# A decoder layer: the recurrence takes over a second weight product and its mix is made block by block on GpSimd

## The chip, the cores and the metric

The kernel runs on one core of a Trainium2 chip. The metric is the device time of one execution in microseconds. The core has TensorE (matrix products into PSUM), VectorE, ScalarE and GpSimd (elementwise work; GpSimd reads and writes SBUF only), SyncE, which issues the DMA transfers, and an SBUF of 128 partitions. Each engine works through its instructions in the order in which they are written, and waits at semaphores.

## The reference

A batch of 32 sequences of 256 positions with 256 channels goes through attention with 16 query heads and one key and value head, a gated recurrence, and a quantized linear layer, each with a residual. What the change touches is the recurrence:

```python
def step(carry, xs):
    r, state = carry
    qt, kt, vt = xs
    r = decay * r + kt * vt
    retained = (qt * r).reshape(B, D)
    inp = retained @ Wi.T + bi
    gate = jax.nn.sigmoid(inp @ Wg.T + bg)
    blended = gate * state + (1.0 - gate) * inp
    state = jnp.tanh(blended @ A.T + inp @ Bm.T)
    out = state @ Wo.T + bo
    return ((r, state), out)
```

Only `state` depends on the step before. `inp`, `gate`, `(1 - gate) * inp` ("mix") and `inp @ Bm.T` ("drive") can be computed for all positions of a sequence beforehand.

## The kernel before

The kernel has three stages. In the **first stage** it works sequence by sequence ("batch"), in a software pipeline. A slot is one pass of `body(s)`, and in it seven pipeline stages work on different batches: LN, QKV, MAXES (largest score of each row), MAXROW, SCORES (scores and their exponentials), TAIL (value product, output projection, residual, second layer norm) and GATE (`inp`, `gate`, mix and drive). A slot has 16 steps. In each, TensorE computes one score product (L696) and one pair of products for the maxima (L708), VectorE reduces the maxima (L1205), ScalarE takes the exponentials (L923, a helper that stands for all its copies and activations). The scores and the maxima alternate between two PSUM banks each, so a product may start when the bank of two steps ago has been read. Between the score products stand longer pieces, by step number: `turn4` of the normalized input at 0 (L629), `weigh` at 1 and 9 (L651, the value products), the query product at 2, the key and value product at 4 (L744), Wi's product at 6 (`dense`, L637), Wo of attention at 7 (L764, behind the transpose of the context), Wg's at 12 (L637), and `drive_rows` at 14 (L669): `inp @ Bm.T` for the batch, whose result ScalarE copies to `drive` and SyncE stores to HBM. On VectorE `blend` (L1179) makes `mix` at step 14, also stored to HBM, and `scale_gate` (L1184) writes the gate, times 1024, into the SBUF tile `gate` at step 15.

In the **second stage** the recurrence runs over 256 positions, all 32 batches at once, in chunks `c` of four positions. One of three PSUM banks (`cbank`) collects a chunk: first its drive, which is transposed into the bank from `dblk` (`turn_drive`, L817, two a chunk), then A's product with the mix (`mix_product`, L830, four a chunk). The mix is read from `mix_half`, which holds it for half of the positions, ordered by batch and then by position: neighbouring moving elements lie 128 words apart. Both are made one chunk ahead, one piece in each step (`fill_chunk`). Beside them stands a quarter of the output rows of an earlier chunk (`rows_quarter`, L806). Then come the 20 products of the step itself (L866): A in three bf16 parts (`Apart`) times gate times state, where VectorE has split the product into `uh` (L1295) and a remainder `ul` (L1300), made from `u` (L1297). ScalarE takes the tanh of the sum, and VectorE makes the next `uh` from it. After its `ul`, VectorE does a piece of the third layer norm in each step (`row_work`, L1269 to L1281), and GpSimd two small operations a chunk for it (L390, L392). The third stage, the quantized layer, is not touched.

Tile names in the trace are those of the underlying buffers: `late` and `pool` are large buffers with many views, `bank` is any PSUM bank, `cin` also holds `dblk`, `attn` the present gates, `xres` the states.

## Time and profile before

| | |
|---|---|
| median of 3 runs | 1221.59 us (1218.26 to 1221.66) |
| the profiled execution | 1220.19 us, its span 1218.3 us |
| TensorE matmul, busy | 1166.4 us (96%) |
| TensorE weight load, busy | 925.5 us (76%) |
| VectorE, busy | 946.3 us (78%) |
| ScalarE, busy | 644.5 us (53%) |
| GpSimd, busy | 310.1 us (25%) |

A busy share is taken over the whole span, so it hides that the stages have different limits. Matmul records overlap, since the array is pipelined: what a product costs is the distance from its start to the start of the next, not its duration. The profile's times are counted from the start of the span.

### The profile page before, as it was taken

The numbers are of one execution on the slowest core, as the hardware profiler recorded it, in microseconds if no ns is written. First come the engines' busy times: TensorE is split into PE (matmuls) and PEld (weight loads), VectorE is DVE, ScalarE is ACT, GpSimd is POOL, SyncE is SP. The second block draws the span as 40 slices with busy tenths as digits, with TensorE's granted clock in tenths as the row PEclk, the third lists the DMA queues.
The fourth block names the chain that finished last, engine by engine and source line by source line (L and its number), as shares of the span: only waits on it lengthen the run. The fifth ranks groups of instructions, "written<-read, shape, count | busy, mean of one in ns | idle before, by whom it ended". The sixth has DMA issues, their size and how long they took to land.

```text
span 1218.3 us, 33143 instructions
## 1 busy us (share of the span) xinstructions
PE 1166.4 (96%) x12517; PEld 925.5 (76%) x12517; DVE 946.3 (78%) x3137; ACT 644.5 (53%) x1481; POOL 310.1 (25%) x497
## 2 busy tenths in 40 slices
PE   4789999999999999999999999889999999999978
PEld 3456777777777777777777776568999999999978
DVE  4778888888888888888888887444777787777867
ACT  2255666666666666666666665643333333333356
POOL 2122333223232322323232231231111111111170
PEclk8689999999999999999999999999999999999989
DMA  7434444553544454354445433444331111111115
GB/s 159 85 76 109 119 121 110 122 126 105 122 118 123 110 121 132 100 123 115 125 110 122 126 97 79 148 112 119 106 107 55 54 55 54 51 58 49 43 75 203
DMA packets 131835, 126.20 MB, mean 104 GB/s; under 512 B 16222, under 2 KB 124510, under 8 KB 128606
## 3 DMA queue, kind: packets, MB, share of 16 engines
q1 hardware_dynamic: 129688, 123.98, 38.3%
q8 instruction: 100, 1.64, 0.6%
q14 instruction: 57, 0.47, 0.1%
q10 hardware_dynamic: 1990, 0.12, 0.1%
HBM read 77.64 MB, written 46.14 MB: 102 GB/s over the span
## 4 chain that ended last, share of the span: by engine, by line
PE 90%; DVE 3%; DMA 3%; issue 2%; ACT 1%; SPq 1%; ACTq 0%; POOL 0%; DVEq 0%; POOLq 0%
PE bank L637 14%; PE bank L866 11%; PE bank L830 10%; PE bank L651 9%; PE bank L696 9%; PE bank L708 9%; PE bank L764 5%; PE bank L629 5%; PE bank L806 4%; PE bank L669 4%; PE bank L677 2%; PE bank L744 2%; PE bank L817 2%; DMA q_parts<-late 1%; PE bank L892 1%
## 5 line engine op out<-in xcount | busy, mean ns | idle before, releaser
L1205 DVE TENSOR_REDUCE late<-bank 128x2 f32<-128x512 f32 x512 | 343.9, 683 | 128.0 <-PE bank L708 122.8
L923 ACT ACTIVATE pool<-bank 128x512 f32<-128x512 f32 x512 | 299.4, 600 | 210.7 <-PE bank L696 210.5
L708 PE MATMUL bank<-late,pool 96*128 96x256 bf16 x1024 | 201.5, 280 | 14.5 <-DVE late L1205 8.3
L696 PE MATMUL bank<-pool,late 97*128 97x512 bf16 x512 | 194.9, 384 | 1.4 <-ACT pool L923 1.4
L708 PEld LDWEIGHTS bank<-late,pool 96*128 96x128 bf16 x1024 | 99.2, 100 | 105.3 <-DVE late L1205 20.0
L923 ACT ACTIVATE xres<-bank 128x64 f32<-128x64 f32 x256 | 57.4, 224 | 214.3 <-PE bank L866 213.3
L923 ACT ACTIVATE late<-bank 128x512 f32<-128x512 f32 (+1 forms) x192 | 102.7, 535 | 59.9 <-PE bank L651 34.6
L339 POOL TENSOR_SCALAR ln<-ln 128x2 f32<-128x2 f32 x64 | 14.7, 229 | 441.3 <-DVE ln L1128 441.3
L651 PE MATMUL bank<-pool,late 128*32 128x256 f32 x2048 | 126.2, 388 | 0.2 <-ACT pool L923 0.2
L866 PE MATMUL bank<-uh,Apart 128*128 128x32 f16 x3060 | 117.5, 177 | 1.3 <-DVE uh L1295 1.0
L1295 DVE TENSOR_TENSOR uh<-attn,xres 128x64 f16<-128x64 f32 x255 | 57.5, 226 | 64.9 <-ACT xres L923 63.5
L866 PEld LDWEIGHTS bank<-uh,Apart 128*128 128x128 bf16 x3060 | 101.3, 96 | 8.2 <-DVE uh L1295 4.6
L806 PEld LDWEIGHTS bank<-WoT,xhat 128*128 128x128 f32 x512 | 103.8, 206 | 4.2 <-ACT xhat L923 0.2
L806 PE MATMUL bank<-WoT,xhat 128*128 128x128 f32 x512 | 101.9, 281 | 0.0
L651 PEld LDWEIGHTS bank<-pool,late 128*32 128x32 f32 x2048 | 60.7, 111 | 49.2 <-issue 16.8
L866 PE MATMUL bank<-ul,Apart 128*128 128x32 f16 x2040 | 91.8, 177 | 0.0
L390 POOL TENSOR_SCALAR ln<-ln 128x1 f32<-128x1 f32 x64 | 17.4, 272 | 280.1 <-DVE ln L1274 280.1
L830 PE MATMUL bank<-late,AT 128*128 128x128 f32 x256 | 80.6, 403 | 0.0
L830 PE MATMUL bank<-pool,AT 128*128 128x128 f32 x256 | 80.4, 404 | 0.0
L696 PEld LDWEIGHTS bank<-pool,late 97*128 97x128 bf16 x512 | 49.6, 97 | 38.0 <-issue 25.4
L1300 DVE TENSOR_TENSOR ul<-u,uh 128x32 f16<-128x32 f32 x510 | 75.1, 189 | 0.0
L1297 DVE TENSOR_TENSOR u<-attn,xres 128x32 f32<-128x32 f32 x510 | 73.2, 185 | 0.0
(127 smaller groups left out, 2226.6 us busy)
## 6 DMA issues: line engine op xcount, KB each, us to landing
pool<-q_parts SPq DMA_DIRECT2D x192, 128.0 KB, 4.1
q_parts<-late SPq DMA_DIRECT2D x96, 128.0 KB
xin<-in_x_dram SPq DMA_DIRECT2D x32, 256.0 KB, 3.1
xres<-in_x_dram SPq DMA_DIRECT2D x32, 256.0 KB, 3.1
cin<-in_ctx_dram SPq DMA_DIRECT2D x32, 256.0 KB, 3.4
x_rows<-xres SPq DMA_DIRECT2D x32, 256.0 KB, 2.2
mix_parts<-mix SPq DMA_DIRECT2D x32, 256.0 KB, 2.4
drive_rows<-late SPq DMA_DIRECT2D x32, 256.0 KB, 2.5
```

What stands on the lines that cost most here:

```text
L629: ins = pe.transpose(tbank[:, k * S + m * P:k * S + (m + 1) * P], src[:, m, k * P:(k + 1) * P], ident[:, :])
L637: ins = pe.matmul(dst[:, m * S:(m + 1) * S], w[:, k, m * P:(m + 1) * P], act[:, k, :], start=(k == 0), stop=(k == KD - 1))
L651: ins = pe.matmul(hbank[32 * j:32 * (j + 1), e * S:(e + 1) * S], vst[:, r, kt, :], prob[:, g, kt, 4 * e + j, :], start=(kt == 0), stop=(kt ...
L696: pe.matmul(sbank[step % 2][:, :], kb[0:MROW + 1, r, kt * P:(kt + 1) * P], qx[0:MROW + 1, r, h:h + 2, :], start=True, stop=True).then_inc( ...
L708: ins = pe.matmul(mbank[step % 2][:, e * S:(e + 1) * S], qx[0:MROW, r, h + e, m * P:(m + 1) * P], kb[0:MROW, r, :], start=True, stop=True)
L806: ins = pe.matmul(sbank[c % 2][:, half * P:(half + 1) * P], by_batch[:, c % 2, k, :], WoT[:, k, half * P:(half + 1) * P], start=(k == 0), ...
L830: ins = pe.matmul(cbank[c % 3][:, m * P:(m + 1) * P].rearrange("p (t b) -> p t b", b=B), AT[:, k, m * P:(m + 1) * P], mix_half[c // HALF][ ...
L866: ins = pe.matmul(acc[:, m], Apart[:, w, k, m * P:(m + 1) * P], rhs[:, q % 2, k, :], start=False, stop=(rhs is ul and k == KD - 1 and w == ...
L923: act.activation(dst, src, func, **kw).then_inc(V(signal), 1)
L1205: dve.tensor_reduce(mx[:, s.ring(MAXES, 2), H * m + h:H * m + h + 2], mbank[step % 2][:, :].rearrange("p (e q) -> p e q", e=2), AX_X, ALU. ...
L1297: dve.tensor_tensor(u[:, j, k], g[:, k], last[:, k], ALU.mult).then_inc(V("u_full"), 1)
L1300: dve.tensor_tensor(ul[:, j, k], u[:, j, k], uh[:, j, k], ALU.subtract).then_inc(V("u_low"), 1)
```

## The change

Three parts. `inp` takes the place of mix and drive in HBM: after ScalarE has made it, SyncE stores it (`store_inp`), and the second stage loads it into `inp_half` in the layout that `mix_half` had. Bm's product is no longer made per batch (`drive_rows` goes, with its copy, its stores and the loads of `dblk`), but in the recurrence (`inp_product`, four a chunk, in place of the two transposes); it reads four neighbouring positions of each batch and writes the bank in position order. The mix of a chunk is made by GpSimd two chunks ahead (`mix_block`: gate - 1024, then times `inp`, 128x256 elements each) into `mix4`, a block of its own per parity of the chunk; VectorE makes the one of chunk 0. A's weights carry the scale that was 0.5 before.

Further, the attention's Wo product moves from step 7 to 8, Wg's from 12 to 13, and the gate's tanh from 13 to 15. The last two batches' `inp` is kept for the first half directly (`keep_inp`).

The diff, cut to its core:

```diff
-D1_ORDER = [("kv", QKV, 1, 0), ("inp", GATE, 1, 0), ("drive", GATE, 1, 0)]
+D1_ORDER = [("kv", QKV, 1, 0), ("inp", GATE, 1, 0)]
...
+            def mix_block(c):
+
+                if c == 1:
+                    pl.wait_ge(V("gate_ready"), B)
+                    pl.wait_ge(V("early_inp"), 16 * 3)
+                    pl.wait_ge(V("kept_inp"), 2)
+                if c == HALF:
+                    pl.wait_ge(V("late_inp"), 16 * (B // 2))
+                wait(pl, V("step_summed"), 4 * (c - 2) + 1)
+                t = 4 * (c % HALF)
+                pl.tensor_scalar(mix4[:, c % 2], gate[:, :, 4 * c:4 * c + 4, :], -GATE_SCALE, None, ALU.add)                  .then_inc(V("mix_begun"), 1)
+                pl.wait_ge(V("mix_begun"), c)
+                pl.tensor_tensor(mix4[:, c % 2], mix4[:, c % 2],
+                                 inp_half[c // HALF][:, :, :, t:t + 4].rearrange("p k b t -> p k t b"), ALU.mult)                  .then_inc(V("mix_made"), 1)
+
+            mix_block(1)
             for n in range(S // 16):
                 for c in range(4):
+                    if 4 * n + c + 2 < 2 * HALF:
+                        mix_block(4 * n + c + 2)
                     if 4 * n + c >= 3:
                         rstd3(n, c - 3)
...
-            def drive_rows(s, dst):
...
-                for m in range(KD):
-                    for k in range(KD):
-                        ins = pe.matmul(dst[:, m * D:(m + 1) * D], inp[:, k, m * P:(m + 1) * P], BmT[:, k, :],
-                                        start=(k == 0), stop=(k == KD - 1))
-                ins.then_inc(V("d_drive"), 1)
...
-                    if step == 12 and s.active(GATE):
+                    if step == 13 and s.active(GATE):
                         pe.wait_ge(V("inp_ready"), s.count(GATE, 2, 2))
                         bank_free(pe, D0_ORDER, s, 2)
                         dense(dbank[0], WgT, inp, V("d_gate"))
...
-                    if step == 14 and s.active(GATE) and not last and not nearly:
-                        drive_rows(s, dbank[1])
...
+            def inp_product(c, m, k):
+
+                if c == 0 and m == 0 and k == 0:
+                    pe.wait_ge(V("early_inp"), 16 * 3)
+                    pe.wait_ge(V("kept_inp"), 2)
+                if c == HALF and m == 0 and k == 0:
+                    pe.wait_ge(V("late_inp"), 16 * (B // 2))
+                t = 4 * (c % HALF)
+                pe.matmul(cbank[c % 3][:, m * P:(m + 1) * P].rearrange("p (t b) -> p b t", b=B),
+                          BmT[:, k, m * P:(m + 1) * P], inp_half[c // HALF][:, k, :, t:t + 4],
+                          start=(m == 0 and k == 0), stop=False, skip_group_check=True)
...
                 ins = pe.matmul(cbank[c % 3][:, m * P:(m + 1) * P].rearrange("p (t b) -> p t b", b=B),
-                                AT[:, k, m * P:(m + 1) * P],
-                                mix_half[c // HALF][:, k, :, t:t + 4].rearrange("p b t -> p t b"),
+                                AT[:, k, m * P:(m + 1) * P], mix4[:, c % 2, k],
                                 start=False, stop=False, skip_group_check=True)
...
             def fill_chunk(c, piece):
-                if piece < KD:
-                    turn_drive(c, piece)
+                if c > 1:
+                    inp_product(c, piece // KD, piece % KD)
                 mix_product(c, piece // KD, piece % KD)
...
+            for c in range(2):
+                for piece in range(4):
+                    inp_product(c, piece // KD, piece % KD)
...
-                    if step == 13 and s.active(GATE):
+                    if step == 15 and s.active(GATE):
...
-                    if step == 14 and s.active(GATE) and s.batch(GATE) != B - 2:
-                        blend(s)
```

The order of TensorE's instructions in the first stage, from step 11 of a slot to the first step of the next. L677 turns the heads at step 11, L637 is Wg's product, L669 Bm's, and L629 with `xhat` is step 0 of the next slot. Before:

```order
628 L677 MATMUL bank<-ident,late 128x128 x4
629 L696 MATMUL bank<-pool,late 128x512
630 L708 MATMUL bank<-late,pool 128x256 x2
631 L637 MATMUL bank<-inp,WgT 128x256 x4
632 L696 MATMUL bank<-pool,late 128x512
633 L708 MATMUL bank<-late,pool 128x256 x2
634 L696 MATMUL bank<-pool,late 128x512
635 L708 MATMUL bank<-late,pool 128x256 x2
636 L669 MATMUL bank<-BmT,inp 128x256 x4
637 L696 MATMUL bank<-pool,late 128x512
638 L708 MATMUL bank<-late,pool 128x256 x2
639 L696 MATMUL bank<-pool,late 128x512
```

And after, where L637, L656, L668, L609 and L601 are the lines of L677, L696, L708, L637 and L629:

```order
618 L637 MATMUL bank<-ident,late 128x128 x4
619 L656 MATMUL bank<-pool,late 128x512
620 L668 MATMUL bank<-late,pool 128x256 x2
621 L656 MATMUL bank<-pool,late 128x512
622 L668 MATMUL bank<-late,pool 128x256 x2
623 L609 MATMUL bank<-inp,WgT 128x256 x4
624 L656 MATMUL bank<-pool,late 128x512
625 L668 MATMUL bank<-late,pool 128x256 x2
626 L656 MATMUL bank<-pool,late 128x512
627 L668 MATMUL bank<-late,pool 128x256 x2
628 L656 MATMUL bank<-pool,late 128x512
629 L668 MATMUL bank<-late,pool 128x256 x2
```

Bm's product is gone, Wg's stands one step later, and behind it three pairs of score products follow each other (steps 14, 15 and 0) with nothing between.

TensorE in the recurrence, a step without and a step with a transpose, before:

```order
1605 L866 MATMUL bank<-uh,Apart 128x32 x12
1606 L866 MATMUL bank<-ul,Apart 128x32 x8
1607 L830 MATMUL bank<-pool,AT 128x128
1608 L806 MATMUL bank<-WoT,xhat 128x128
1609 L866 MATMUL bank<-uh,Apart 128x32 x12
```

And after (L770 is Bm's product, L778 A's, L757 the output rows, L813 the step):

```order
1589 L813 MATMUL bank<-uh,Apart 128x32 x12
1590 L813 MATMUL bank<-ul,Apart 128x32 x8
1591 L770 MATMUL bank<-pool,BmT 128x32x4
1592 L778 MATMUL bank<-cin,AT 128x128
1593 L757 MATMUL bank<-WoT,xhat 128x128
```

Each step has one product more, and A's reads `cin` (where `mix4` lies) instead of `pool`.

GpSimd in the recurrence, before:

```order
278 L390 TENSOR_SCALAR ln3<-ln3 128x1
279 L392 TENSOR_TENSOR ln3<-ln3,power 128x1
280 L390 TENSOR_SCALAR ln3<-ln3 128x1
281 L392 TENSOR_TENSOR ln3<-ln3,power 128x1
```

And after (L401 and L403 are `mix_block`, L387 and L389 what L390 and L392 were):

```order
288 L401 TENSOR_SCALAR cin<-gate 128x256
289 L403 TENSOR_TENSOR cin<-cin,pool 128x256
290 L387 TENSOR_SCALAR ln3<-ln3 128x1
291 L389 TENSOR_TENSOR ln3<-ln3,power 128x1
```

Ahead of each chunk's two small operations stand two on 256 elements, in front of which GpSimd waits for the sum of the chunk's first step.

## Rows read from the trace of the kernel before

**Rows 1.** Busy time by stretch: its bounds, length, each engine's, clock, DMA share, GB/s
```profile
500.00:523.70 23.70, 23.66 (x187) 17.25 (x183) 19.76 (x47) 15.23 (x32) 6.97 (x10) 1.00 0.47 116
...
950.00:1050.00 100.00, 100.00 (x1906) 97.61 (x1904) 80.48 (x488) 35.63 (x118) 16.94 (x40) 1.00 0.19 55
```
**Rows 2.** Page, the chain that ended last, share by engine
```profile
PE 90%; DVE 3%; DMA 3%; issue 2%; ACT 1%; SPq 1%; ACTq 0%; POOL 0%; DVEq 0%; POOLq 0%
```
**Rows 3.** TensorE's timeline, first stage, steps 14 and 15: start, length, engine, instruction
```profile
504.59 1.89 PE L669 MATMUL bank<-BmT,inp 128*128 128x256 f32 x8
506.32 0.38 PE L696 MATMUL bank<-pool,late 97*128 97x512 bf16 x1
506.54 0.38 PE L708 MATMUL bank<-late,pool 96*128 96x256 bf16 x2
```
**Rows 4.** VectorE's timeline, the same stretch
```profile
506.96 0.69 DVE L1205 TENSOR_REDUCE late<-bank 128x2 f32<-128x512 f32 x1 [0.72 <-PE bank L708]
507.57 0.66 DVE L1184 TENSOR_SCALAR gate<-th 128x512 f32<-128x512 f32 x1
```
**Rows 5.** Timeline of two and a half steps of the recurrence, TensorE, ScalarE and VectorE
```profile
903.01 0.31 PE L817 MATMUL bank<-ident,cin 128*128 128x128 f32 x1
...
903.15 0.60 PE L830 MATMUL bank<-pool,AT 128*128 128x128 f32 x2
...
903.19 0.22 ACT L923 ACTIVATE xres<-bank 128x64 f32<-128x64 f32 x1 [1.08 <-PE bank L866]
...
903.45 0.23 DVE L1295 TENSOR_TENSOR uh<-attn,xres 128x64 f16<-128x64 f32 x1 [0.31 <-ACT xres L923]
903.57 0.40 PE L806 MATMUL bank<-WoT,xhat 128*128 128x128 f32 x2
...
903.81 0.45 PE L866 MATMUL bank<-uh,Apart 128*128 128x32 f16 x12
903.81 0.30 DVE L1300 TENSOR_TENSOR ul<-u,uh 128x32 f16<-128x32 f32 x2
...
904.11 0.35 PE L866 MATMUL bank<-ul,Apart 128*128 128x32 f16 x8
...
904.31 0.66 PE L830 MATMUL bank<-pool,AT 128*128 128x128 f32 x2
...
904.76 0.23 DVE L1295 TENSOR_TENSOR uh<-attn,xres 128x64 f16<-128x64 f32 x1
...
905.04 0.47 PE L866 MATMUL bank<-uh,Apart 128*128 128x32 f16 x12
...
906.31 0.34 PE L866 MATMUL bank<-uh,Apart 128*128 128x32 f16 x7
```
**Rows 6.** Timeline at two places of the first stage where GpSimd and VectorE meet
```profile
24.78 1.15 POOL L363 TENSOR_TENSOR late<-late 128x512 bf16<-128x512 f32 x1 [0.56 <-DVE late L1220]
24.94 1.27 DVE L1151 SCALAR_TENSOR_TENSOR late<-late,masks 128x256 f32<-128x256 bf16 x1
...
803.57 1.94 POOL L353 TENSOR_TENSOR xres<-xres,bo_row 128x256 f32<-128x256 f32 x2
...
804.23 0.69 DVE L1179 SCALAR_TENSOR_TENSOR mix<-th,inp 128x512 f32<-128x512 f32 x1 [2.10 <-ACT th L923]
...
804.84 1.23 DVE L1184 TENSOR_SCALAR gate<-th 128x512 f32<-128x512 f32 x1
```
**Rows 7.** Single lines over the span: shortest, median, longest in ns, first and last start
```profile
L1151 DVE SCALAR_TENSOR_TENSOR late<-late,masks x32: 483/485/1276, 17.3 to 733.2; 128x256 f32<-128x256 bf16 x32
...
L353 POOL TENSOR_TENSOR xres<-xres,bo_row x64: 718/727/1258, 87.4 to 804.3; 128x256 f32<-128x256 f32 x64
...
L406 POOL TENSOR_SCALAR gate<-gate,gm x32: 695/702/708, 1168.2 to 1189.0; 128x512 f32<-128x512 f32 x32
...
L390 POOL TENSOR_SCALAR ln<-ln x64: 223/276/286, 848.2 to 1164.8; 128x1 f32<-128x1 f32 x64
```
**Rows 8.** Timeline between the stages: GpSimd's last part of A, the first recurrence product
```profile
824.01 1.16 POOL L385 TENSOR_TENSOR Apart<-late,Apart 128x512 bf16<-128x512 f32 x1
...
831.64 0.50 PE L866 MATMUL bank<-uh,Apart 128*128 128x32 f16 x12
```

More of the change, by code:

```diff
@@ L262, in bass_decoder_layer @@
         q_loaded = [sem(f"q_loaded{i}") for i in range(RING)]
-        dblk_loaded = [sem(f"dblk_loaded{i}") for i in range(2)]
         xblk_loaded = [sem(f"xblk_loaded{i}") for i in range(4)]
@@ L738, in body @@
                             turn_norm(s)
-                        if last:
-                            drive_rows(s.before(), sbank[0])
                     if step == 4 and s.active(QKV):
@@ L758, in body @@
                             turn4(cin[:, s.ring(TAIL, 2)], V("t_ctx"))
+                    if step == 8 and s.active(TAIL):
                         pe.wait_ge(V("attnT_ready"), s.count(TAIL, 1, 1))
@@ L768, in body @@
                         pe.wait_ge(V("gated"), s.count(GATE, 1, 1))
-                        if last:
-                            pe.wait_ge(V("inp_ready"), s.count(GATE, 2, 0))
-                        else:
-                            bank_free(pe, D1_ORDER, s, 1)
+                        bank_free(pe, D1_ORDER, s, 1)
                         dense(dbank[1], WiT, rT, V("d_inp"))
@@ L1025, in body @@
                         copy(csq[:, :, :].rearrange("p k q -> p (k q)"), tbank[:, :], "csq_ready", ACT.Square)
-                    if step == 5 and last:
-                        copy_drive(s.before(), sbank[0])
                     if s.active(GATE) and step == (8 if nearly else 7):
                         act.wait_ge(V("d_inp"), s.count(GATE, 1, 1))
-                        wait(act, V("d_drive"), s.count(GATE, 1, 0))
-                        wait(act, V("mixed"), s.count(GATE, 1, 0))
+                        wait(act, V("inp_stored"), s.count(GATE, 16, 0))
+                        if last:
+                            act.wait_ge(V("kept_inp"), 1)
                         for m in range(KD):
@@ L1034, in body @@
                                  bias=bi_c[:, m:m + 1])
-                    if step == 9 and last:
-                        act.wait_ge(V("drive_kept"), 16 * 2)
-                        copy_drive(s, sbank[1])
-                    if step == 15 and s.active(GATE) and not last and not nearly:
-                        copy_drive(s, dbank[1])
             slots(act, body)
-            act.wait_ge(V("gate_ready"), B)
+            act.wait_ge(V("gate_ready"), B - 1)
+            act.wait_ge(V("first_gates"), 1)
             act.wait_ge(V("t_attn"), B)
@@ L1249, in body @@
                         norm(s, LN, xin[:, s.ring(LN, 2)], ln1, xhat, "ln1", "xhat_ready")
+                    if step == 14 and s.active(GATE) and s.batch(GATE) >= B - 2:
+                        keep_inp(s)
                     if step == 15 and s.active(GATE) and s.batch(GATE) != B - 2:
```

156 lines of the change are left out of this document (51 added, 105 removed).

## The prediction

> **What bounds the kernel now.** I read three things in this order: busy time by stretch, the order of work on TensorE inside one stretch of each kind, and who waits for whom there.
>
> The program has two long stages. In the first (up to about 742 us) a new batch enters every 23.7 us, and in a stretch of that length TensorE matmuls are busy for 23.66 us [rows 1]. VectorE has 19.76 us and is the next one. So whatever TensorE no longer does there shortens the period, until VectorE's order of work answers too late. In the second stage (831 to 1159 us) 256 steps of a recurrence follow each other, four to a chunk. TensorE is busy for 100.00 of 100 us with 1906 matmul records [rows 1]. A chunk has 98 of them (4 times 20 of the recurrence, 8 of AT's product, 8 of Wo's, 2 transposes), so a chunk takes 100 x 98 / 1906 = 5.14 us. That TensorE is full does not mean that it alone sets the end here: the chain of waits is 90% TensorE, but 3% is VectorE [rows 2], and in the step on which the rows stand the first product of the recurrence starts 0.05 us after `uh` is written (904.76 + 0.23, then 905.04) [rows 5]. TensorE's other products fill exactly the time in which ScalarE and VectorE make the next `uh`. Both limits lie side by side: one has to count the filling work and the chain.
>
> **Bm's product leaves the first stage.** Eight records from 504.59 to the next score product at 506.32, that is 1.73 us a batch [rows 3]. It is on the engine that is full. VectorE's `mix` operation goes too, ScalarE's copy and the two stores of 256 KB; none of them is on the limiting path. But the fillers are regrouped: Wg's product moves from step 12 to 13, and steps 14, 15 and 0 have no long filler ahead of their score products. One short step is 0.22 + 0.22 = 0.44 us (506.32 to 506.54, and as much for the second product) [rows 3]. The maximum scores of a step alternate between two banks. A bank filled from 506.54 is first read at 506.96 and done at 507.65 [rows 3, 4], 1.11 us later, 1.15 with the signal. So three short steps in a row cannot keep 0.44 each: the third may start its maximum product 1.15 us after the first, not 0.88. That is a new wait of 0.27 us on TensorE, for `max_taken`, at step 0. Before, no three short steps met: L669 stood between them. The later Wo product (step 8 for 7) makes VectorE wait for `d_wo` at step 8; behind it stands the reduction of step 9, which TensorE needs only at step 11, after 1.9 us of value products. I take it at nothing. The tanh of the gate, now at step 15, holds VectorE until it can scale; the reduction of step 0 waits behind that, needed at step 2, after step 1's value products of 1.9 us. Also nothing. The new period is 23.71 - 1.73 + 0.27 = 22.25 us. Of the 32 products 30 stand in such slots (26 or 27 in the full ones, the others while the pipeline drains, where TensorE's wait for the exponentials could swallow some): 30 x 1.46 = 44 us less. Bounds: 30 x 1.2 = 36 if the waits double, 30 x 1.73 = 52 if there are none.
>
> **Between the stages.** The last two Bm products (3.5 us) go. The chain there is TensorE, ScalarE, VectorE in turns; after it, eight of the new products stand ahead of the first step, and they may not start before GpSimd has split A, which ends at 824.01 + 1.16 = 825.17 [rows 8]. 825.2 + 8 x 0.24 + 4 x 0.24 + 0.9 for the first tanh and `uh` = 829.0, against 831.64 now [rows 8]; with the dearer product below, 830.5. I take 2 us less.
>
> **What the recurrence gets.** Per chunk two transposes go (0.14 us each, 903.01 to 903.15) and four products inp x Bm come, one a step. AT's product now reads a block that is contiguous. Prices: AT's product, reading four-byte elements 512 bytes apart, holds TensorE 0.42 us (903.15 to 903.57); Wo's, of the same size but contiguous, 0.24 us (903.57 to 903.81) [rows 5]. So the mix product falls to 0.24. The new one reads runs of four neighbours, and writes PSUM in strides, which no row shows. Its cost lies between 0.24 and 0.42 us. I take 0.24, since most of its neighbours are adjacent as in Wo's. Then the filler is 0.72 us a step where now it is 0.66 or 0.80. The room for it is what the chain leaves: a step that the chain sets took 906.31 - 905.04 = 1.27 us, and 0.50 of it are the 20 products (903.81 to 904.31) [rows 5], which leaves 0.77. 0.72 fits. A chunk without other trouble is 4 x 1.27 = 5.08 us for 5.14: 64 x 0.06 = 4 us less. At 0.42 the filler is 0.90 and the step 1.40.
>
> **GpSimd makes the mix, and that is the open term.** Twice per chunk it now works on 128x256 elements in SBUF: a one-input operation (half of the 0.70 us one on 512 elements, with the fixed part of 0.28 us, L390 on one element, kept: 0.28 + 0.42 / 2 = 0.49 us) and a two-input one of 0.73 us [rows 7]. The trace shows what such an operation does to VectorE. L1151, an operation on two SBUF inputs, takes 0.485 us (median), but 1.27 when GpSimd's L363 had started 0.16 us before: L1151 ended 0.28 us after GpSimd did [rows 6, 7]. The reverse: from 803.57 two L353 of GpSimd, 0.73 us each by their median, take 1.94 us together, since the second meets L1179 (804.23, 0.69 us) and waits for it; the next VectorE operation, L1184, then waits in its turn: 1.23 us for 0.66 [rows 4, 6, 7]. So the two exclude each other and GpSimd gets in between two VectorE operations that stand back to back. `uh`, `u` and `ul` all read two SBUF inputs.
>
> The Trainium skill, "SBUF — State Buffer", section "SBUF: two separate sides", calls the pair that VectorE and GpSimd share "an exclusive lock, not a bandwidth split", held for the whole instruction. By that rule the change makes the recurrence slower; the rows above agree, except that the waiting operation starts some 0.2 us before the other has ended.
>
> Where does it fall? The block is gated by `step_summed` of the chunk's first step, the same signal on which ScalarE starts its tanh. Count from that start, 903.19. The one-input operation runs to about +0.55; released 0.2 us before its end, it holds `uh` (natural start +0.26) until +0.35: 0.09 us. The two-input one follows after 0.08, at +0.63, when `u` is being written. It holds whatever comes next, about 0.73 - 0.2 = 0.53 us, plus the rest of the running one. `ul` would start 0.36 us after `uh` (903.45, 903.81) and TensorE needs it 0.30 us after its first product (903.81 to 904.11) [rows 5], with 0.08 us to spare. So TensorE waits about 0.55 us in the middle of the step, and in-order nothing else can fill that. With the 0.09: 0.65 us a chunk, on 62 chunks 40 us. Low: `uh` escapes and a part falls in the gap, 0.45 us, 28 us. High: both operations hold in full, 0.8, and the two-input one, which reads `inp` at 512-byte steps, grows as TensorE's own strided read does against its contiguous one, by some 0.2 us: 1.0, 62 us. The nearest row is the contiguous L353, so I take 0.65.
>
> The Trainium skill, "GPSIMD Engine Reference", section "7. Performance pitfalls for Q7 kernels", prices reads at a byte step over 8 at 2.9 cycles an element instead of 1.9. An estimate by that page: 256 more cycles, 0.21 us a chunk, 13 us in all; no row here shows it for GpSimd.
>
> **The sum,** on the profiled execution (1220.2 us, its span 1218.3): 1220.2 - 44 - 2 - 4 + 40 = 1210. The median of the three runs is 1.4 us above the profiled one, so 1211.6 on its scale. Since both uncertain signs of the strided read point up, I put the forecast at 1213 us.
>
> **Rivals.** (B) GpSimd's operations slip into VectorE's gap. VectorE is idle or on a PSUM operand from the end of `ul` (about 904.11) to the next `uh` at 904.76 [rows 5]. If the two-input operation came 0.3 us later it would fall there, and cost at most 0.1 us a chunk. For: the gap is as long as the operation's hold. Against: the signal fixes the phase, and on the wrong side. Time: 1221.6 - 50 + 0 to 6 = 1172 to 1178; with half the price, 1195. (C) Slower: the new product costs what today's strided read costs. The point from which it decides is 0.29 us (0.77 - 0.48); above that TensorE's filler, not the chain, sets the step. At 0.42 the step is 1.40 us, 256 x (1.40 - 1.285) = 29 us more instead of 4 less; `uh`'s delay is then hidden, so 0.55 x 62 = 34 for the hold: 1221.6 - 46 + 29 + 34 = 1239, with the longer two-input read 1252. For: PSUM's strided writes are unmeasured, and L830 shows that the pattern matters. Against: runs of four. (D) The first stage does not give its time back, as VectorE's order (its waits for `d_wo` and the tanh) makes a new period of 23.2 or more: 15 us saved in place of 44, 1242 with the rest as forecast. Against: VectorE has over 2 us a period left.
>
> **How the numbers follow.** Forecast 0.50, its own range 1200 to 1236; B 0.21; C 0.18; D 0.11. A measurement of this kernel tells about 0.3% from nothing, 3.7 us. The forecast's case holds 0.30 faster, 0.11 within, 0.09 slower; B all faster; C 0.01 faster, 0.17 slower; D 0.01 faster, 0.02 within, 0.08 slower. Sum: faster 0.53, same 0.13, slower 0.34. The range leaves out half of B and the top of C: 1178 to 1247.
>
> **What would show it.** The full slots of the first stage are 22.25 us apart, with a wait of TensorE for the reduction once a slot; near 23.2 is D. The step of the recurrence is 1.27 us in three of four and one step of each chunk is longer by 0.5 to 0.8 us with `u` or `ul` inflated; no inflation is B; steps of 1.40 throughout, TensorE full and the new product 0.4 apart from its successor, is C. GpSimd's two-input operation shows 0.73 us, or about 0.95 if its stride costs. I would be wrong at the root if VectorE's small operations, of 32 columns, were not held at all, since the rows of a hold are all of larger ones.

## The result, and the profile after

| | before | after |
|---|---|---|
| median (4 runs each) | 1220.28 us (1218.26 to 1221.66) | 1185.76 us (1184.26 to 1186.2) |
| ratio after to before | | 0.9716, 95% interval 0.9697 to 0.9735 |
| profiled execution; its span | 1220.2; 1218.3 us | 1185.6; 1183.7 us |
| moved by DMA | 126.20 MB | 109.30 MB |

The change makes the kernel 34.5 us faster. The forecast was 1213 us, 8.6 us less than the 1221.6 us that it takes for the kernel before. The time lies inside the range of 1178 to 1247, whose lower end stood for half of rival B.

Three marks on TensorE's timeline show where the time went: the first product of the recurrence, its last one, and the end. In the profiled executions (before, after) they are at 831.64 and 790.41, at 1159.24 and 1125.64, and at 1218.3 and 1183.7.

| stretch | forecast | measured |
|---|---|---|
| up to the first recurrence product | -46 | -41.2 |
| recurrence, first to last product (327.6 to 335.2) | -4 + 40 = +36 | +7.6 |
| the rest | 0 | -1.0 |

So what stands ahead of the recurrence gave 4.8 us less than forecast, and the recurrence lost 28.4 us less. It is the recurrence that makes the gap of 24 us between the sum of 1210 and the profiled 1185.6 us.

**The first stage.** Busy time by stretch, after, one slot and 100 us of the recurrence (bounds, length, then busy time of PE, PEld, DVE, ACT, POOL, clock, DMA share, GB/s):

```profile
525.00:547.36 22.36, 22.20 (x178) 15.75 (x176) 19.19 (x46) 14.62 (x33) 6.95 (x10) 1.00 0.48 114
950.00:1050.00 100.00, 100.00 (x1975) 96.46 (x1975) 81.90 (x474) 33.30 (x112) 46.85 (x77) 1.00 0.09 28
```

Against [rows 1] a slot is 22.36 us for 23.7, and TensorE has 0.16 us of idle time in it where it had 0.04. TensorE's timeline after, in steps 14, 15 and 0 of a slot (L656 the scores, L668 the maxima), answers to [rows 3]:

```profile
505.65 0.38 PE L656 MATMUL bank<-pool,late 97*128 97x512 bf16 x1
505.87 0.38 PE L668 MATMUL bank<-late,pool 96*128 96x256 bf16 x2
506.09 0.38 PE L656 MATMUL bank<-pool,late 97*128 97x512 bf16 x1
506.31 0.38 PE L668 MATMUL bank<-late,pool 96*128 96x256 bf16 x2
506.81 0.38 PE L656 MATMUL bank<-pool,late 97*128 97x512 bf16 x1
507.13 0.38 PE L668 MATMUL bank<-late,pool 96*128 96x256 bf16 x2
```

Steps 14 and 15 start at 505.65 and 506.09, 0.44 us apart. Step 0's score product starts at 506.81, 0.50 us after the maxima ahead of it in place of 0.22, and its maxima 0.32 after that: 0.28 + 0.10 = 0.38 us of delay. Two waits stand there. The score product wants the bank of step 14, which ScalarE reads from 506.07 for 0.60 us; the maxima want theirs from VectorE's reduction, 506.29 to 506.94. The forecast had the second of them alone, at 0.27. ScalarE's and VectorE's timelines, the latter for [rows 4] (an x2 is two operations back to back):

```profile
506.07 1.08 ACT L873 ACTIVATE pool<-bank 128x512 f32<-128x512 f32 x2 [1.52 <-PE bank L656]
```

```profile
506.29 1.29 DVE L1155 TENSOR_REDUCE late<-bank 128x2 f32<-128x512 f32 x2 [0.20 <-PE bank L668]
```

**The recurrence.** The chain that ended last, by engine, for [rows 2]:

```profile
PE 32%; DVE 1%; issue 0%; POOL 0%; ACT 0%; DVEq 0%; POOLq 0%
```

It is followed back over a third of the span only, so its shares can't be set beside those of before; that TensorE leads it and VectorE comes next is all it tells. Timeline after of one step and the start of the next two, TensorE, ScalarE's tanh, VectorE and GpSimd (L770 inp x Bm, L778 A's product, L757 output rows, L813 the step, L401 and L403 the mix block, L1245 `uh`, L1250 `ul`), for [rows 5]:

```profile
895.25 0.47 PE L770 MATMUL bank<-pool,BmT 128*128 128x128 f32 x2
...
895.44 0.22 ACT L873 ACTIVATE xres<-bank 128x64 f32<-128x64 f32 x1 [1.05 <-PE bank L813]
...
895.49 0.86 POOL L401 TENSOR_SCALAR cin<-gate 128x256 f32<-128x256 f32 x1 [2.63 <-PE bank L813]
895.55 0.39 PE L778 MATMUL bank<-cin,AT 128*128 128x128 f32 x2
...
895.69 0.27 DVE L1245 TENSOR_TENSOR uh<-attn,xres 128x64 f16<-128x64 f32 x1 [0.28 <-ACT xres L873]
895.78 0.39 PE L757 MATMUL bank<-WoT,xhat 128*128 128x128 f32 x2
...
896.02 0.47 PE L813 MATMUL bank<-uh,Apart 128*128 128x32 f16 x12
896.10 0.29 DVE L1250 TENSOR_TENSOR ul<-u,uh 128x32 f16<-128x32 f32 x2
...
896.44 0.85 POOL L403 TENSOR_TENSOR cin<-cin,pool 128x256 f32<-128x256 f32 x1
...
897.01 0.36 DVE L1245 TENSOR_TENSOR uh<-attn,xres 128x64 f16<-128x64 f32 x1
...
897.43 0.47 PE L813 MATMUL bank<-uh,Apart 128*128 128x32 f16 x12
```

The new product holds TensorE 0.30 us (895.25 to 895.55), A's 0.23, the output rows 0.24: filler of 0.77 us. GpSimd's first operation is not the 0.49 us of the forecast but 0.86. So the second one starts at 896.44, just behind the end of `ul` (896.39), not while `u` is written. It then holds only the next `uh` (0.36 us for 0.23). A step is measured here from the first of its 20 products to that of the next step. From the middle of the recurrence, the means of four steps in a row are 1.41, 1.31, 1.27 and 1.30 us; before they were 1.24, 1.27, 1.35 and 1.30. They are counted from the step whose products follow the addition (that at 896.02), so the fourth is the one in which the addition meets `uh` at its end. The single lines over the span, after, for [rows 7] (shortest, median, longest in ns):

```profile
L401 POOL TENSOR_SCALAR cin<-gate x63: 848/861/921, 788.0 to 1112.2; 128x256 f32<-128x256 f32 x63
...
L403 POOL TENSOR_TENSOR cin<-cin,pool x31: 848/857/866, 789.0 to 944.0; 128x256 f32<-128x256 f32 x31
```

**Between the stages**, after, for [rows 8]: GpSimd's last part of A, the eight new products, the mix block of chunk 1, the wait for it, the first step:

```profile
784.88 1.15 POOL L382 TENSOR_TENSOR Apart<-late,Apart 128x512 bf16<-128x512 f32 x1
...
786.08 2.05 PE L770 MATMUL bank<-pool,BmT 128*128 128x128 f32 x16 [0.69 <-POOL Apart L382]
...
787.97 1.06 PE L778 MATMUL bank<-cin,AT 128*128 128x128 f32 x8
...
788.01 0.87 POOL L401 TENSOR_SCALAR cin<-gate 128x256 f32<-128x256 f32 x1 [1.98 <-DVE gate L1117]
...
788.96 0.85 POOL L403 TENSOR_TENSOR cin<-cin,pool 128x256 f32<-128x256 f32 x1
...
789.86 0.71 PE L778 MATMUL bank<-cin,AT 128*128 128x128 f32 x4 [0.83 <-POOL cin L403]
...
790.41 0.45 PE L813 MATMUL bank<-uh,Apart 128*128 128x32 f16 x12
```

From the end of GpSimd's split (786.03) to the first step are 4.4 us; the forecast had 3.8, and before it was 6.5 (825.17 to 831.64) [rows 8]. In it TensorE waits 0.83 us for chunk 1's own mix block, since the pieces of A's product for chunk 1 stand ahead of the first step. The forecast had priced the blocks in the recurrence alone.

### The profile page after: what moved, and what is told of

It reads as the page before. It is cut to its first block and busy times, and to the rows that moved or that the text cites. A ratio compares the mean times of both kernels' runs of the same rounds, so it can differ in the third digit from the quotient of the medians.

```text
span 1183.7 us, 33264 instructions
## 1 busy us (share of the span) xinstructions
PE 1125.3 (95%) x12645; PEld 880.0 (74%) x12645; DVE 941.2 (80%) x3109; ACT 623.9 (53%) x1449; POOL 409.4 (35%) x623
## 2 busy tenths in 40 slices
DMA packets 113524, 109.30 MB, mean 92 GB/s; under 512 B 14550, under 2 KB 106198, under 8 KB 110294
## 5 line engine op out<-in xcount | busy, mean ns | idle before, releaser
L873 ACT ACTIVATE pool<-bank 128x512 f32<-128x512 f32 x512 | 292.8, 600 | 173.4 <-PE bank L656 173.3
L668 PE MATMUL bank<-late,pool 96*128 96x256 bf16 x1024 | 202.0, 280 | 15.6 <-DVE late L1155 8.6
L656 PE MATMUL bank<-pool,late 97*128 97x512 bf16 x512 | 196.1, 385 | 4.7 <-ACT pool L873 1.2
L668 PEld LDWEIGHTS bank<-late,pool 96*128 96x128 bf16 x1024 | 97.1, 100 | 107.3 <-DVE late L1155 21.0
L873 ACT ACTIVATE late<-bank 128x512 f32<-128x512 f32 (+1 forms) x160 | 84.8, 530 | 75.6 <-PE bank L623 52.1
L813 PE MATMUL bank<-uh,Apart 128*128 128x32 f16 x3060 | 117.4, 177 | 1.9 <-DVE uh L1245 1.7
L1245 DVE TENSOR_TENSOR uh<-attn,xres 128x64 f16<-128x64 f32 x255 | 69.3, 272 | 60.6 <-ACT xres L873 60.6
L401 POOL TENSOR_SCALAR cin<-gate 128x256 f32<-128x256 f32 x63 | 54.3, 862 | 164.9 <-PE bank L813 162.8
L813 PEld LDWEIGHTS bank<-uh,Apart 128*128 128x128 bf16 x3060 | 95.1, 96 | 15.3 <-DVE uh L1245 3.9
L757 PE MATMUL bank<-WoT,xhat 128*128 128x128 f32 x512 | 99.5, 279 | 0.0
L778 PE MATMUL bank<-cin,AT 128*128 128x128 f32 x512 | 98.6, 276 | 0.8 <-POOL cin L403 0.8
L813 PE MATMUL bank<-ul,Apart 128*128 128x32 f16 x2040 | 93.7, 178 | 0.0
L656 PEld LDWEIGHTS bank<-pool,late 97*128 97x128 bf16 x512 | 49.7, 98 | 48.2 <-issue 38.1
L757 PEld LDWEIGHTS bank<-WoT,xhat 128*128 128x128 f32 x512 | 78.3, 195 | 0.0
L778 PEld LDWEIGHTS bank<-cin,AT 128*128 128x128 f32 x512 | 77.4, 192 | 1.0 <-POOL cin L403 1.0
L1250 DVE TENSOR_TENSOR ul<-u,uh 128x32 f16<-128x32 f32 x510 | 75.1, 189 | 0.0
```

Source lines behind the costliest of these rows:

```text
L656: pe.matmul(sbank[step % 2][:, :], kb[0:MROW + 1, r, kt * P:(kt + 1) * P], qx[0:MROW + 1, r, h:h + 2, :], start=True, stop=True).then_inc( ...
L668: ins = pe.matmul(mbank[step % 2][:, e * S:(e + 1) * S], qx[0:MROW, r, h + e, m * P:(m + 1) * P], kb[0:MROW, r, :], start=True, stop=True)
L757: ins = pe.matmul(sbank[c % 2][:, half * P:(half + 1) * P], by_batch[:, c % 2, k, :], WoT[:, k, half * P:(half + 1) * P], start=(k == 0), ...
L778: ins = pe.matmul(cbank[c % 3][:, m * P:(m + 1) * P].rearrange("p (t b) -> p t b", b=B), AT[:, k, m * P:(m + 1) * P], mix4[:, c % 2, k], s ...
L813: ins = pe.matmul(acc[:, m], Apart[:, w, k, m * P:(m + 1) * P], rhs[:, q % 2, k, :], start=False, stop=(rhs is ul and k == KD - 1 and w == ...
L873: act.activation(dst, src, func, **kw).then_inc(V(signal), 1)
```

## The experiments

All are edits of the changed kernel (1185.8 us). Theory: the recurrence lost so little because GpSimd's one-input operation takes 0.86 us, and so puts the two-input one behind `ul`. Rivals: VectorE's small operations aren't held at all; or the held time is hidden by TensorE's filler. "Recurrence" is from the first product of the first step that has products to the first product of the last step, in the profiled execution: 335.2 us in the changed kernel. The steps of four are counted as above.

### The phase: a shorter first operation

```diff
-pl.tensor_scalar(mix4[:, c % 2], gate[:, :, 4 * c:4 * c + 4, :], -GATE_SCALE, None, ALU.add)
+pl.tensor_scalar(mix4[:, c % 2], gate[:, :, 4 * c:4 * c + 4, :], one[:, 0:1], -GATE_SCALE, ALU.mult, ALU.add)
```

`one` is a column of ones in SBUF.

> The changed kernel with GpSimd's add written as (gate x 1.0) - 1024, two operations with one scalar from SBUF, instead of one operation with a constant. The form is that of the rounding in the third stage, 0.70 us on 512 elements; the change's own add takes 0.86 us on 256. Theory N (the phase): the add shrinks to about 0.49 us, the multiply starts some 0.35 us earlier, meets u and ul, and holds them; TensorE then waits in the middle of one step of each chunk, 0.4 to 0.55 us, 25 to 34 us in all: about 1215 us. Theory S (small VectorE operations are hardly held by anything): the multiply costs 0.1 to 0.15 us wherever it falls: 1183 to 1188 us.

Measured: 1220.83 us, ratio to before 1.001 (0.9998 to 1.0022), 35 us more than the change. An operation with more arithmetic in it takes 0.48 us, and the kernel loses all that the change had won. Timeline of one step's tanh, VectorE and GpSimd, and the wait of TensorE (L403, L405 the mix block, L1248 `uh`, L1253 `ul`, L816 the step):

```profile
899.14 0.22 ACT L876 ACTIVATE xres<-bank 128x64 f32<-128x64 f32 x1 [1.05 <-PE bank L816]
...
899.20 0.48 POOL L403 TENSOR_SCALAR cin<-gate,one 128x256 f32<-128x256 f32 x1 [2.54 <-PE bank L816]
...
899.39 0.36 DVE L1248 TENSOR_TENSOR uh<-attn,xres 128x64 f16<-128x64 f32 x1 [0.28 <-ACT xres L876]
...
899.77 0.91 POOL L405 TENSOR_TENSOR cin<-cin,pool 128x256 f32<-128x256 f32 x1
...
899.89 0.93 DVE L1253 TENSOR_TENSOR ul<-u,uh 128x32 f16<-128x32 f32 x2
...
900.78 0.36 PE L816 MATMUL bank<-ul,Apart 128*128 128x32 f16 x8 [0.50 <-DVE ul L1253]
```

The step's sum is ready at 899.14, when ScalarE starts on it, and the second operation starts at 899.77: +0.63, as forecast. `ul` takes 0.93 us for 0.29, and TensorE waits 0.50 us in the middle of the step, as the prediction had described it. The first of the four steps is 1.93 us, the last 1.38, the recurrence 370.3: 42.7 us above before, where the forecast had 36. So the hold works as the prediction described it. Both rivals fall: VectorE's small operations are held, and TensorE's filler does not hide it.

Is it the SBUF operand or the second arithmetic operation that makes it short?

```diff
+pl.tensor_scalar(mix4[:, c % 2], gate[:, :, 4 * c:4 * c + 4, :], 1.0, -GATE_SCALE, ALU.mult, ALU.add)
```

> The changed kernel with GpSimd's add as two operations with two constants, (gate x 1.0) - 1024. Tells which part of the form makes the add of 0.86 us short: if it is the second operation, the add takes 0.48 us here too and the kernel shows 1221 us as with the scalar from SBUF; if it is the scalar from SBUF, the add stays at 0.86 us and the kernel at 1186 us. I expect the first (0.6 to 0.4).

Measured: 1215.77 us, 0.998 (0.9963 to 0.9996); recurrence 366.5. With two constants it is shorter still:

```profile
L401 POOL TENSOR_SCALAR cin<-gate x63: 404/405/405, 787.7 to 1142.2; 128x256 f32<-128x256 f32 x63
```

It is the second operation, not the operand. The first of the four steps is 1.94 us, as in the run before, and the last one is back at 1.30. In that step `uh` meets the addition. On the mean `uh` there takes 0.28 us with this form, as with the 0.86 us one, and 0.35 with the scalar in SBUF. So how long `uh` is held went with the scalar in SBUF, and not with the length of the addition.

### The phase alone: the same operations, the second one later

```diff
                 pl.wait_ge(V("mix_begun"), c)
+                wait(pl, V("u_high"), 4 * (c - 2) + 2 if c > 1 else 0)
```

> The changed kernel with one wait more: GpSimd's multiply of a block waits until uh of the second step after is written, so that it starts as u and ul run. The add stays at 0.86 us. Theory N: u or ul is held by 0.5 us or more in one step of each chunk, 28 to 37 us more in all: about 1217 us. Theory S: within 3 us of the changed kernel, 1186 us.

Measured: 1216.74 us, 0.9991 (0.9976 to 1.0007), recurrence 367.9. On GpSimd the addition keeps its 0.86 us and the multiply has 0.89 for 0.85. What changes is the multiply's start (L404), from behind `ul` of one step to beside `ul` of the next, that is from +1.00 to +1.95 us, counted from the tanh:

```profile
898.62 0.23 ACT L874 ACTIVATE xres<-bank 128x64 f32<-128x64 f32 x1 [1.05 <-PE bank L814]
...
900.55 0.95 DVE L1251 TENSOR_TENSOR ul<-u,uh 128x32 f16<-128x32 f32 x2
900.57 0.89 POOL L404 TENSOR_TENSOR cin<-cin,pool 128x256 f32<-128x256 f32 x1 [1.03 <-DVE uh L1246]
```

The long step, 1.93 us, is now the second of the four, one behind that of the first experiment. A start 0.95 us later costs 31 us, and one 0.37 us earlier cost 35.

### What GpSimd's blocks cost in all

```diff
                 for c in range(4):
-                    if 4 * n + c + 2 < 2 * HALF:
-                        mix_block(4 * n + c + 2)
...
-                    pe.wait_ge(V("mix_made"), c + 1)
+                    pe.wait_ge(V("mix_made"), min(c, 1) + 1)
```

Only chunk 1's block is made, so A's product of the chunks from 2 on reads blocks of chunk 0 or 1, and the output is not the reference's.

> The changed kernel in which GpSimd makes no mix block after the first; TensorE reads the blocks of chunks 0 and 1 throughout, so the output is not the reference's. What GpSimd's blocks cost in all. Both theories: the two delays of uh seen in the trace (0.04 and 0.13 us a chunk) go and the chunk falls from 5.28 to about 5.09 us, 11 us less: 1175 us. If the time stays near 1186, TensorE's filler sets the step and GpSimd costs nothing.

Measured: 1173.01 us, 0.9626 (0.9611 to 0.964). All steps are 1.27 us, the recurrence 323.8, which is 3.8 less than before: the forecast's -4. The blocks cost the changed kernel 12.7 us in all, 335.2 - 323.8 = 11.4 of them in the recurrence, not 40. In the other 1.4 us its recurrence only starts earlier, at 788.98 for 790.41 us. That lies within what this start differs by from run to run: with all blocks made it was 788.45 in the run before.

### The new product read at a stride

```diff
-cbank[c % 3][:, m * P:(m + 1) * P].rearrange("p (t b) -> p b t", b=B)
+cbank[c % 3][:, m * P:(m + 1) * P].rearrange("p (t b) -> p t b", b=B)
...
-inp_half[c // HALF][:, k, :, t:t + 4]
+inp_half[c // HALF][:, k, :, t:t + 4].rearrange("p b t -> p t b")
```

> The changed kernel with the same Bm product in the other order of its moving elements: batch by batch at 512 bytes' distance, written to PSUM contiguously, as A's product with the mix was read before the change. Theory R (the run of four neighbours makes the price): the product rises from 0.30 to 0.42 us, the filler to 0.89 and the step to 1.39 us, 18 to 25 us more than the changed kernel: about 1207 us. The rival (the stride of the read has no part, the old price was another thing): 1186 us.

Measured: 1217.74 us, 0.9989 (0.998 to 0.9998), 10 us above what was expected. One step on TensorE's timeline:

```profile
901.41 0.66 PE L770 MATMUL bank<-pool,BmT 128*128 128x128 f32 x2
901.89 0.40 PE L779 MATMUL bank<-cin,AT 128*128 128x128 f32 x2
902.13 0.39 PE L757 MATMUL bank<-WoT,xhat 128*128 128x128 f32 x2
902.35 0.46 PE L814 MATMUL bank<-uh,Apart 128*128 128x32 f16 x12
902.66 0.35 PE L814 MATMUL bank<-ul,Apart 128*128 128x32 f16 x8
902.86 0.66 PE L770 MATMUL bank<-pool,BmT 128*128 128x128 f32 x2
```

The product takes 0.48 us (901.41 to 901.89), not 0.42, and every step 1.45 us: 0.48 + 0.24 + 0.22 of filler and 0.51 for the 20 products. Here TensorE alone sets the step, as rival C had it, and no step of the four is longer than the others. Reading at 512 bytes in place of runs of four (with the PSUM write contiguous in place of strided) costs 0.18 us a product and 32 us in the kernel.

The expected 0.42 was the price in another place. In the trace of before, A's product, read in the same way, took 0.42 us behind a transpose (903.15 to 903.57) [rows 5]. Directly behind the 20 products of a step it took 0.49, from 904.31 [rows 5] to the next product:

```profile
904.80 0.40 PE L806 MATMUL bank<-WoT,xhat 128*128 128x128 f32 x2
```

The new product stands in that dearer place. In the changed kernel it takes 0.30 us there, but eight of them one behind the other, between the stages, take 787.97 - 786.08 = 1.89 us, 0.24 each. So its runs of four and its strided PSUM write cost nothing against a contiguous product; the 0.06 us belong to the place.

### The places of Wo, Wg and the tanh

Wo back at step 7, Wg at 12, the tanh at 13:

```diff
-                    if step == 8 and s.active(TAIL):
+                    if step == 7 and s.active(TAIL):
...
-                    if step == 13 and s.active(GATE):
+                    if step == 12 and s.active(GATE):
...
-                    if step == 15 and s.active(GATE):
+                    if step == 13 and s.active(GATE):
```

> The changed kernel with attention's Wo product back at step 7, Wg's at 12 and the tanh at 13. Theory P (short steps in a row wait for the reductions): steps 13, 14, 15 and 0 are now four short ones, TensorE waits twice, about 0.15 to 0.3 us more a slot than the 0.38 us of the changed kernel, 30 slots: 4 to 9 us more, about 1192 us. The rival (the new places do nothing for the time): 1184 to 1188 us.

Measured: 1204.59 us, 0.9888 (0.9873 to 0.9902). The slot is 23.03 us, 0.67 more than with the change, where at most 0.3 were expected. Then the moves apart; first the first pair of lines (Wo):

> The changed kernel with attention's Wo product alone back at step 7, so that step 8 is a short one. Both moves undone together made the slot 0.67 us longer (23.03 for 22.36). Theory P (short steps in a row): step 8 stands alone between two long ones, so nothing waits; 22.36 us a slot and 1186 us. The rival (the gain of the moves lies with Wo, for example by the transposes of the context that ScalarE has to copy first): 0.3 us or more a slot, 1194 us or more.

Measured: 1189.56 us, 0.9768 (0.9754 to 0.9783); slot 22.49, 0.13 more than the change, where nothing or 0.3 was expected. Then the other two pairs (Wg and the tanh):

> The changed kernel with Wg's product back at step 12 and the tanh at 13, Wo left at 8. Theory P: steps 13, 14, 15 and 0 are short, four in a row; the whole 0.67 us a slot is here: 23.0 us a slot and 1204 us. The rival (it lies with Wo): 22.4 us and 1187 us.

Measured: 1204.18 us, 0.9893 (0.9876 to 0.9909); slot 23.03, so all of the 0.67. TensorE's timeline there, and ScalarE's of the same stretch:

```profile
515.49 0.39 PE L656 MATMUL bank<-pool,late 97*128 97x512 bf16 x1
516.80 0.38 PE L656 MATMUL bank<-pool,late 97*128 97x512 bf16 x1 [0.60 <-ACT pool L873]
```

```profile
515.33 0.83 ACT L873 ACTIVATE th<-bank,bg_c 128x256 f32<-128x256 f32 x2
516.04 1.76 ACT L873 ACTIVATE pool<-bank 128x512 f32<-128x512 f32 x3
```

With Wg at step 12 there are four short steps in a row, and the tanh of 0.83 us stands among their exponentials: TensorE's next score product waits for ScalarE. With the places of before, removing 1.73 us of TensorE's work from a slot brings 0.68 us of it; the later Wg and tanh bring another 0.67. No run moves Wg and the tanh apart, so the share of each stays open.

### Smaller holds, and a version that beats both

Which part of the remaining 12.7 us is what? First the multiply reading a contiguous row of `inp` (other values than the kernel needs, and so another output):

```diff
-inp_half[c // HALF][:, :, :, t:t + 4].rearrange("p k b t -> p k t b"), ALU.mult)
+inp_half[c // HALF][:, :, t % 32:t % 32 + 1, :].rearrange("p k b t -> p k (b t)")[:, :, 0:P].rearrange("p k (t b) -> p k t b", b=B), ALU.mult)
```

> The changed kernel in which GpSimd's multiply reads 128 neighbouring elements per half of inp instead of elements 512 bytes apart; it multiplies by the wrong values, so the output is not the reference's. Theory N: the multiply falls from 0.86 us to the 0.73 us of the residual additions, ends before the next uh would be held (0.13 us a chunk now), and the time falls by 62 x 0.13 = 8 us, to 1178 us. The rival (the stride is not what lengthens it): 0.86 us still and 1186 us.

Measured: 1175.32 us, 0.9652 (0.9638 to 0.9667), recurrence 326.5. The multiply falls from 0.857 to 0.727 us, as long as L353 in [rows 7]:

```profile
L403 POOL TENSOR_TENSOR cin<-cin,pool x31: 722/727/734, 787.0 to 937.9; 128x256 f32<-128x256 f32 x31
```

Those 0.13 us are what overlapped the next `uh`; the first of the four steps falls from 1.41 to 1.30 us. Instead, the strided multiply can be cut into two halves of 128 elements, each released behind a `ul` (TensorE then waits for each half by itself):

```diff
+            def multiply(c, k):
+                if c > 1:
+                    pl.wait_ge(V("u_low"), 2 * (4 * (c - 2) + (3 if k else 1)))
+                t = 4 * (c % HALF)
+                pl.tensor_tensor(mix4[:, c % 2, k], mix4[:, c % 2, k],
+                                 inp_half[c // HALF][:, k, :, t:t + 4].rearrange("p b t -> p t b"), ALU.mult)\
+                  .then_inc(V("mix_made"), 1)
```

> The changed kernel with the multiply of a block cut in two of 128 elements, each behind ul of a step of its own (the second and the fourth of the chunk). Theory N: a half takes about 0.28 + 0.58 / 2 = 0.57 us, fits between ul and the next uh, and holds nothing; the 0.04 us of the add stays. 8 us less: 1178 us. The rival (any multiply of GpSimd in the step costs about 0.1 us, wherever it is): two of them, 1190 us or more.

Measured: 1177.1 us, 0.9659 (0.9644 to 0.9674), recurrence 326.4. Two steps are still at 1.30, the one with the addition among them. So the addition is made short (as in the first experiment) and put behind a `ul` too:

```diff
-                wait(pl, V("step_summed"), 4 * (c - 2) + 1)
+                if c == 2:
+                    pl.wait_ge(V("step_summed"), 1)
+                wait(pl, V("u_low"), 2 * 4 * (c - 2))
```

> As the one before, and the add in its shorter form (0.48 us), started behind ul of the chunk's first step instead of at the step's sum. Theory N: nothing of GpSimd's meets uh, u or ul any more; the steps are 1.27 us each as in the kernel without blocks: 10 us less than the changed kernel, 1175 us. The rival (the short add, which held uh by 0.13 us where it began with the tanh, finds something to hold here too): 1180 us or more.

Measured: **1172.1 us** (1171.66 to 1173.32), 0.9624 (0.9608 to 0.964), recurrence 323.3, all steps 1.27. GpSimd's three operations and VectorE's next `uh` after each:

```profile
895.08 0.48 POOL L413 TENSOR_SCALAR cin<-gate,one 128x256 f32<-128x256 f32 x1 [0.66 <-DVE ul L1264]
...
895.60 0.23 DVE L1259 TENSOR_TENSOR uh<-attn,xres 128x64 f16<-128x64 f32 x1 [0.28 <-ACT xres L888]
...
896.40 0.52 POOL L398 TENSOR_TENSOR cin<-cin,pool 128x128 f32<-128x128 f32 x1 [0.84 <-DVE ul L1264]
...
896.87 0.23 DVE L1259 TENSOR_TENSOR uh<-attn,xres 128x64 f16<-128x64 f32 x1
```

Every `uh` has its undisturbed 0.23 us. The recurrence equals that of the kernel without the blocks (323.8), so GpSimd's work now costs nothing there; the kernel is 13.7 us faster than the change as made. Last, the same with Wg one step later, at 14:

```diff
-                    if step == 13 and s.active(GATE):
+                    if step == 14 and s.active(GATE):
```

> The best version so far (multiply in halves, short add, all behind ul; 1172 us) with Wg's product one step later still, at 14, so that never more than two short steps meet (12 and 13, 15 and 0). Theory P taken alone: the last 0.38 us of waiting in a slot goes, 21.98 us a slot, 30 x 0.38 = 11 us less, 1161 us. The rival (VectorE is behind at steps 12 and 13, since the head sums, the scaling and the norm of steps 11 and 12 stand ahead of its reductions; TensorE then waits there instead): 22.4 to 22.8 us a slot, 1172 to 1184 us.

Measured: 1184.37 us, 0.9735 (0.9711 to 0.9759), 12 us slower than without it; the recurrence keeps its 323.3, the slot grows to 22.76. The rival of the expectation held: over the span TensorE's products for the maxima wait 19.7 us for VectorE's reductions, and 8.7 in the run before. Of the three places tried for Wg (12, 13, 14) that of the change is the best.

## Why the prediction was right or wrong

**What bounds the kernel, right.** TensorE in the first stage; in the recurrence TensorE's filler and the chain side by side. After, the filler of 0.77 us just fits the room of 0.77, and steps without a hold are 1.27 us. One reading was off: the filler of before in a step without a transpose was 0.73 us (904.31 to 905.04), not 0.66. That changes nothing in the sum.

**First stage, -44: nearly, -39.1** up to the end of GpSimd's split (825.17 to 786.03). 30 slots x 1.35 = 40.5 us. Most of the other 1.4 us lies in the start: the first Wg product of all is at 123.87 us for 122.68, and in runs with the same instructions up to there it is anywhere from 119.8 to 123.9. The new wait at step 0, behind the row of short steps, came, as 0.38 us and not 0.27: ScalarE's exponential of step 14 makes the score product late before VectorE's reduction makes the maxima late, and the forecast had only the reduction. That the moves of Wo and the tanh cost nothing held. What the prediction didn't see is what they are good for: left in place, Wg and the tanh would have taken back 0.67 us a slot, and Wo 0.13. Rival D's slot of 23.2 or more is close to what the old places give, 23.03.

**Between the stages, -2: -2.1,** from 6.5 to 4.4 us behind GpSimd's split. The terms had added up to 3.8 us, 2.6 less than before, and were rounded to 2. One was missing, TensorE's wait for chunk 1's mix block, 0.83 us; so that the sum fits is in part luck.

**The recurrence without GpSimd, -4: right** (-3.8 without the blocks). The new product took 0.30 us, not 0.24, within the bounds and just at the point from which rival C decides, 0.29. That its pattern costs no more than a contiguous one was right (0.24 each among eight). What the prediction left out is the place directly behind the 20 products, 0.06 us. C's mechanism was shown by the strided read: at 0.48 us the step is 1.45, which costs 32 us.

**GpSimd's blocks, +40: wrong, +11.4 in the recurrence.** This is the step that failed: "The one-input operation runs to about +0.55", with 0.49 us taken from L406 at half its size [rows 7]. It measured 0.86 us. L406 is another form, with two arithmetic operations; the new one has one. The same form as the new one, on more than two elements, was in the trace of before once, on 512:

```profile
L377 POOL TENSOR_SCALAR late<-AT x1: 1938/1938/1938, 819.4 to 819.4; 128x512 f32<-128x512 f32 x1
```

The prediction didn't use this row. After the change the same line (L374) takes 1.72 us, with a single one-input operation of VectorE beside its start:

```profile
L374 POOL TENSOR_SCALAR late<-AT x1: 1721/1721/1721, 780.5 to 780.5; 128x512 f32<-128x512 f32 x1
```

Half of 1.72 is 0.86. With that duration the prediction's own arithmetic gives the multiply a start at 0.06 + 0.86 + 0.08 = +1.00 in place of +0.63 (measured: 896.44 - 895.44 = 1.00), behind `ul`, and the hold of 0.53 us doesn't occur. What it said would follow from 0.49 does follow from it, a little dearer: with 0.48 and 0.41 us the kernel takes 1220.8 and 1215.8 us. So one duration, too small by 0.37 us, made 40 us of what is 11. The Trainium skill, "SBUF — State Buffer", section "SBUF: two separate sides", has a VectorE instruction with two SBUF inputs and a GpSimd instruction that reads SBUF exclude each other for a whole instruction. The traces agree for the two-input multiply (a `ul` of 0.93 us for 0.29) and not for the one-input addition, which reads `gate` in SBUF: it runs from 895.49 to 896.35, `uh`, which has two SBUF inputs, starts within it at 895.69 and takes 0.27 us for 0.23.

**The rivals.** B (GpSimd's operations slip into VectorE's gap, 1172 to 1178, at half the price 1195) named what happened: the two-input operation came 0.37 us later than forecast. The changed kernel is between its two times, because the multiply is 0.86 us, not 0.73, and reaches into the next `uh`; with 0.73 it takes 1175.3. The sentence against B, "the signal fixes the phase, and on the wrong side", was the mistake: the signal fixes the start of the first operation, and that operation's length fixes the second. The reading that VectorE is idle or on a PSUM operand in the gap was not right either: the statistics of the third layer norm there read SBUF, as their one input. They took 0.42 us under GpSimd's multiply (L1222, 896.32) as they did in the trace of before (L1272, 904.02).

**The stride on GpSimd.** The forecast allowed some 0.2 us for it, the trace shows 0.857 - 0.727 = 0.13. The estimate by the Trainium skill, "GPSIMD Engine Reference", section "7. Performance pitfalls for Q7 kernels", was 0.21 us; the measurement decides.

What stays open: why the form with one arithmetic operation is about twice as long as the one with two, or more (0.86 us for 0.41 on 256 elements, 1.72 for 0.70 on 512), and why TensorE's first f32 product behind the step's 20 takes 0.06 us more than the same product elsewhere. The runs show both, and not their causes.

## What to carry to other kernels

When a moved operation is priced from a row, take a row of the same form: the same number of arithmetic operations and the same kinds of operands, even if it stands there once and on another size. Where two engines hold each other up, a duration also sets the place at which the next operation meets the other engine, so work out the time for the price twice as high and half as high, and see whether the conflict is still there. And an operation that can be put anywhere is best released by the end of the other engine's critical group: cut small enough for the gap, it cost nothing here (323.3 us of recurrence with it, 323.8 without).

## What the runs showed of the hardware

- GpSimd's `tensor_scalar` on 128x256 f32 took 0.86 us with one arithmetic operation (an added constant), 0.48 with two of which one reads a scalar in SBUF, 0.41 with two constants. Writing the addition as (x times 1) plus a constant halved it.
- GpSimd's `tensor_tensor` on 128x256 f32 took 0.727 us with contiguous operands, 0.857 with one read at 512-byte steps, and 0.52 for half of that.
- The two-input operation stopped VectorE's two-input ones (`ul` 0.93 us for 0.29). The one-input addition of 0.86 us made a `uh` under it only 0.05 us longer on the mean, as did the one of 0.41 us; the one of 0.48 us, with a scalar in SBUF, made it 0.13 us longer.
- TensorE's f32 product on 128x128 held the engine 0.24 us where the moving block is contiguous, and as long, among eight in a row, where it is in runs of four elements and PSUM is written in strides. Read at 512-byte steps, beside a contiguous write, it was 0.42 us behind a transpose.
- Directly behind the 20 products of a step the product in runs of four took 0.30 us, and the one at 512-byte steps 0.48 to 0.49.
